# Expert gates spread by DMA and multiplied on GpSimd, the residual added on TensorE, unit-matrix transposes in seven slots a chunk, and new slots

## The diff under test

The bfloat16 split of the gates, the selector and its matmuls are gone. The eight gate rows are written to DRAM once a chunk, each is read back broadcast to 128 partitions into one of two buffers `grow`, and GpSimd multiplies the hidden tile by it. Scale and offset of the first norm are no longer applied to `h1` on GpSimd: TensorE adds the turned, scaled `h1T` with the unit matrix onto the feed-forward result in PSUM (eight more matmuls a chunk), and DVE adds the bias `fb2_s` from there. In seven slots of a chunk TensorE writes four transposes of the unit matrix into the next `hT` bank before it waits for the scan; the real transposes overwrite them. Many slot numbers move by one to four.

```diff
+        S_WARM = (4, 14, 32, 36, 38, 46, 55)
-        S_M1, S_GATE, S_M2 = (6, 8, 11, 13, 14, 16, 18, 20), (27, 35, 36, 39, 43, 45, 46, 49), (52, 52, 56, 58, 60, 62, 63, 67)
+        S_M1, S_GATE, S_M2 = (6, 8, 11, 13, 14, 16, 18, 19), (26, 35, 35, 38, 42, 42, 45, 49), (52, 52, 56, 58, 60, 62, 65, 67)
...
# sync engine (DMA issue), new
+            def gates(c):
+                yield STEPS * c + S_GT[1] + 1
+                w.wait_ge(s_gTf, c + 1)
+                w.wait_ge(s_mg, E * (c - 1))
+                eng.dma_start(g_dram[c % 2], gTf[0:E, :]).then_inc(s_gdram, 16)
+                for ex in range(E):
+                    yield STEPS * c + S_GATE[ex] - 2
+                    i = E * c + ex
+                    w.wait_ge(s_gdram, 16 * (c + 1))
+                    w.wait_ge(s_mg, i - 1)
+                    eng.dma_start(grow[i % 2][:, :], g_dram[c % 2, ex:ex + 1, :].to_broadcast([P, T])).then_inc(s_grow[i % 2], 16)
...
# TensorE
+            def keep_busy(bank, n):
+
+                for k in range(n):
+                    pe.transpose(bank[:, k % G * P:(k % G + 1) * P], ident[:, :], ident[:, :])
+
             def turn(i):
                 q, j = divmod(i, J)
+                if (i + G) % STEPS in S_WARM:
+                    w.wait_ge(s_sum, i - NHT + 1)
+                    keep_busy(hT[i % NHT], G)
                 w.wait_ge(s_scan, G * (q + 1))
                 w.wait_ge(s_sum, i - NHT + 1)
...
                     for m in range(F):
                         t = pe.matmul(post_bank(c, j - j % 2)[:, j % 2 * DM:(j % 2 + 1) * DM], fT[:, m, j * P:(j + 1) * P],
-                                      f2_s[:, m, :], start=(m == 0), stop=(m == F - 1))
+                                      f2_s[:, m, :], start=(m == 0), stop=False)
+                    for k in range(K):
+                        t = pe.matmul(post_bank(c, j - j % 2)[:, j % 2 * DM + k * P:j % 2 * DM + (k + 1) * P], h1T[:, k, j * P:(j + 1) * P],
+                                      ident[:, :], start=False, stop=(k == K - 1))
...
-                for ex in range(E):
-                    yield at + S_GATE[ex]
-                    if ex:
-                        w.wait_ge(s_mg, E * c + ex)
-                    else:
-                        w.wait_ge(s_gTf, c + 1)
-                    pe.matmul(moe_ps[:, :], sel[:, ex, :], gT[:, :], start=True, stop=True).then_inc(s_gbc, 1)
...
# VectorE
-                    w.wait_ge(s_aff, 6 * c + 4)
                     w.wait_ge(s_h1tr, K * (c + 1))
-                    dve.tensor_tensor(h1[:, 2 * r:2 * r + 2, :], h1[:, 2 * r:2 * r + 2, :],
-                                      post_bank(c, 2 * r)[:, :].rearrange("p (j d) -> p j d", j=2), ALU.add).then_inc(s_hres, 1)
+                    w.wait_ge(s_hn, 2 * c + 1)
+                    w.wait_ge(s_wrest, N_WREST)
+                    dve.tensor_tensor(h1[:, 2 * r:2 * r + 2, :], post_bank(c, 2 * r)[:, :].rearrange("p (j d) -> p j d", j=2),
+                                      fb2_s[:, :].unsqueeze(1).to_broadcast([P, 2, DM]), ALU.add).then_inc(s_hres, 1)
...
-                for ex in range(E):
-                    yield at + S_GATE[ex] + 1
-                    w.wait_ge(s_gelu, 2 * c + ex // (E // 2) + 1)
-                    w.wait_ge(s_gbc, E * c + ex + 1)
-                    dve.tensor_tensor(hid[:, ex, :], hid[:, ex, :], moe_ps[:, :], ALU.mult).then_inc(s_mg, 1)
...
# GpSimd
-                for r in range(2):
-                    yield at + 37 + r
-                    w.wait_ge(s_h1tr, K * (c + 1))
-                    w.wait_ge(s_b1, 1)
-                    pool.tensor_tensor(h1[:, 2 * r:2 * r + 2, :], h1[:, 2 * r:2 * r + 2, :],
-                                       ln1_s[:, 0:1, :].to_broadcast([P, 2, DM]), ALU.mult).then_inc(s_aff, 1)
-                for r in range(2):
-                    yield at + 36 + r
-                    w.wait_ge(s_aff, 6 * c + r + 1)
-                    pool.tensor_tensor(h1[:, 2 * r:2 * r + 2, :], h1[:, 2 * r:2 * r + 2, :],
-                                       ln1_s[:, 1:2, :].to_broadcast([P, 2, DM]), ALU.add).then_inc(s_aff, 1)
...
+                for ex in range(E):
+                    yield at + S_GATE[ex]
+                    i = E * c + ex
+                    w.wait_ge(s_gelu, 2 * c + ex // (E // 2) + 1)
+                    w.wait_ge(s_grow[i % 2], 16 * (i // 2 + 1))
+                    pool.tensor_tensor(hid[:, ex, :], hid[:, ex, :], grow[i % 2][:, :], ALU.mult).then_inc(s_mg, 1)
```

More of the change, by code:

```diff
@@ L39, in go, with build_block @@
             self.due = next(self.pieces, NEVER)
-def build_block(nc: bass.Bass, x, win, wconv, bconv, wx, wdt, alog, dvec, wout, ln1, ln1_rows, f1, fb1, f2,
-                ln2, ln2_b, m1, mb1, m2, mb2, cent, wroute, ident_in, identb_in, sel_in, out):
+def build_block(nc: bass.Bass, x, win, wconv, bconv, wx, wdt, alog, dvec, wout, fb2, ln1_rows, f1, fb1, f2,
+                ln2, ln2_b, m1, mb1, m2, mb2, cent, wroute, ident_in, out):
     B, L, DM = x.shape
@@ L65, in build_block @@
     b_dram = nc.dram_tensor("b_rows", [2, DS, T], F32).ap()
+    g_dram = nc.dram_tensor("g_rows", [2, E, T], F32).ap()
     out_c = out.rearrange("b (h j p) d -> (b h) p j d", j=J, p=P)
@@ L87, in build_block @@
         wout_s = sb("wout_s", [P, G, DM])
-        ln1_s = sb("ln1_s", [P, 3, DM])
+        fb2_s = sb("fb2_s", [P, DM])
         ln1_col = sb("ln1_col", [P, 2, K])
@@ L127, in build_block @@
         gate = sb("gate", [P, J, E])
-        grem = sb("grem", [P, J, E])
-        gsp = sb("gsp", [P, J, SW], BF16)
-        gT = sb("gT", [SW, T], BF16)
+        grow = [sb(f"grow{i}", [P, T]) for i in range(2)]
         gTf = sb("gTf", [E + 1, T])
@@ L156, in build_block @@
         s_bdram, s_bbc = sem("bdram"), [sem(f"bbc{i}") for i in range(NBB)]
-        N_WFIRST, N_WREST = 12 * 16, 10 * 16
+        s_grow = [sem(f"grow{i}") for i in range(2)]
+        N_WFIRST, N_WREST = 10 * 16, 10 * 16
         s_ms, s_neg, s_css, s_csn, s_csp, s_nega, s_dskip, s_wrc = (
             sem(n) for n in ("ms", "neg", "css", "csn", "csp", "nega", "dskip", "wrc"))
-        N_MS = 4
-        s_b1 = sem("b1")
+        N_MS = 3
         s_bu, s_dA, s_scan, s_carry, s_hT, s_sum = (
@@ L177, in build_block @@
              "f1mm", "fT", "f2mm", "resid", "last"))
-        (s_ginv, s_gl, s_gtop, s_gmask, s_gd, s_gex, s_gem, s_gsum, s_gate, s_gsp, s_gtr, s_gT, s_gttr, s_gTf, s_m1mm, s_m1ev, s_gelu, s_gbc, s_mg, s_m2mm,
+        (s_ginv, s_gl, s_gtop, s_gmask, s_gd, s_gex, s_gem, s_gsum, s_gate, s_gttr, s_gTf, s_gdram, s_m1mm, s_m1ev, s_gelu, s_mg, s_m2mm,
          s_fin) = (sem(n) for n in (
-             "ginv", "gl", "gtop", "gmask", "gd", "gex", "gem", "gsum", "gate", "gsp", "gtr", "gT", "gttr", "gTf", "m1mm", "m1ev", "gelu", "gbc", "mg",
+             "ginv", "gl", "gtop", "gmask", "gd", "gex", "gem", "gsum", "gate", "gttr", "gTf", "gdram", "m1mm", "m1ev", "gelu", "mg",
              "m2mm", "fin"))
@@ L291, in pre @@
                 if c > 2:
-                    yield STEPS * (c - 2) + 46
+                    yield STEPS * (c - 2) + 47
                     w.wait_ge(s_hres, 4 * (c - 2) - 2)
                     load_x(c)
-                yield STEPS * (c - 1) + 36
+                yield STEPS * (c - 1) + 38
                 w.wait_ge(s_brows, c + 1)
@@ L300, in attn @@
             def attn(c):
-                yield STEPS * (c + 1) + 66
+                yield STEPS * (c + 1) + 69
                 w.wait_ge(s_resid, 2 * c + 2)
@@ L317, in moe @@
                     eng.dma_start(m1w[i % NM1][:, :, :], m1[ex]).then_inc(s_m1w[i % NM1], 16)
-            weave(FIRST, [Stream(rest())] + [Stream(f(c)) for c in range(NC) for f in (attn, moe, pre)], main)
+            weave(FIRST, [Stream(rest())] + [Stream(f(c)) for c in range(NC) for f in (attn, gates, moe, pre)], main)
             w.wait_ge(s_out, 16 * (NC + 1))
@@ L340, in pre @@
                 for k in range(K):
-                    yield at - 1 + 2 * k
+                    yield at + 1 + 2 * k
                     w.wait_ge(s_xn, c + 1)
@@ L378, in pre @@
                     elif g % 2 == 0:
-                        yield at + 30 + g
+                        yield at + 29 + g
                     w.wait_ge(s_xs, xs_done(c, g))
@@ L512, in moe @@
                     t.then_inc(s_m1mm, 1)
-                yield at + 22
+                yield at + S_GT[1] - 1
                 w.wait_ge(s_m1ev, E * (c + 1))
[L515 to L521, removed]
+                w.wait_ge(s_gate, c + 1)
                 for j in range(J):
@@ L605, in pre @@
                 for r in range(2):
-                    yield at - 6 + r - early(c)
+                    yield at - 8 + r - early(c)
                     w.wait_ge(s_x[b], 16 * (c // 3 + 1))
@@ L685, in attn @@
                                       xn[b][:, 2 * r:2 * r + 2, :], ALU.add).then_inc(s_hres, 1)
-                yield from stats(2 * c, (at + 27, at + 27, at + 28))
+                yield from stats(2 * c, (at + 26, at + 25, at + 27))
```

(72 more changed lines are left out.)

21 lines of the change are left out of this document (5 added, 16 removed).

## What the kernel has to compute

```python
xn  = layernorm(x)
# branch 1
xs, z = split(xn @ in_proj.T);  xs = silu(conv(xs) + conv_b)
dt_r, Bm, Cm = split(xs @ x_proj.T);  dt = softplus(dt_r @ dt_proj.T + dt_b)
h_t = exp(dt * A) * h_{t-1} + dt * Bm * xs          # 512 channels x 16 states
y   = (sum_n h * Cm + D * xs) * silu(z)
h   = ln(y @ out_proj.T + xn, ln1_w, ln1_b)
f   = leaky_relu(h @ ffn_w1.T + b1) @ ffn_w2.T + ffn_b2
a   = ln(f + h, ln2_w, ln2_b)
# branch 2
gates = top2_softmax(cosine(xn, centroids) + xn @ w_route)
m   = sum_e gates[e] * (gelu(xn @ w1[e] + b1[e]) @ w2[e] + b2[e])
out = x + a + m
```

## The kernel as it stood

| what | value |
|---|---|
| time, median of 3 runs | 2392.78 us (2390.34 to 2394.11) |
| time of the profiled execution | 2392.94 us |
| its span | 2391.2 us |
| mean granted TensorE clock | 0.927 |
| busy: DVE, PE, POOL, ACT | 94%, 86%, 70%, 63% |
| chain that ended last, by engine | DVE 38%, PE 25%, POOL 16%, issue 15%, ACT 5% |
| DMA moved | 116.05 MB, mean 49 GB/s |

### Its profile

One profiled execution on the slowest core, in us unless ns is written; L12 is line 12 of the kernel. 1 busy time (PEld: TensorE's weight loads), 2 busy tenths in 40 slices (PEclk: granted clock), 3 DMA queues, 4 the chain that ended last, 5 costly groups with the idle time before them and its releaser, 6 DMA issues.

```text
span 2391.2 us, 28868 instructions
## 1 busy us (share of the span) xinstructions
PE 2060.2 (86%) x9410; PEld 1327.3 (56%) x9410; DVE 2238.6 (94%) x3005; ACT 1501.7 (63%) x2183; POOL 1680.8 (70%) x1413
## 2 busy tenths in 40 slices
PE   6789897988989799897988989799898988989786
PEld 3356464654647456464655647456464654646554
DVE  4899999999999999999999999999999999999992
ACT  5656757657576666757667576666757657576641
POOL 3567686776867677686776867687686776878662
PEclk8879899999989999899998989999998998989898
DMA  4111111121111111111121111111111121111100
GB/s 144 45 32 40 45 47 46 41 66 41 52 42 54 48 41 58 48 48 43 41 67 41 54 41 53 49 41 58 49 48 41 41 67 41 52 42 49 44 28 13
DMA packets 85162, 116.05 MB, mean 49 GB/s; under 512 B 8898, under 2 KB 51283, under 8 KB 84884
## 3 DMA queue, kind: packets, MB, share of 16 engines
q1 hardware_dynamic: 85012, 114.21, 15.5%
HBM read 105.27 MB, written 8.91 MB: 48 GB/s over the span
## 4 chain that ended last, share of the span: by engine, by line
DVE 38%; PE 25%; POOL 16%; issue 15%; ACT 5%; DVEq 0%; SPq 0%; DMA 0%; POOLq 0%; ACTq 0%
DVE hrows L567 19%; DVE y L579 11%; POOL bu L928 9%; PE hT L330 5%; PE moe_ps L543 5%; PE side_ps L486 3%; PE side_ps L431 3%; PE side_ps L495 3%; DVE hid L729 2%; PE pre_ps L372 2%; DVE pre_ps L642 2%; POOL y L1016 2%; PE pre_ps L390 2%; POOL hres L1033 1%; ACT pre_ps L785 1%
## 5 line engine op out<-in xcount | busy, mean ns | idle before, releaser
L928 POOL TENSOR_TENSOR bu<-xs,bbc 128x1024 f32<-128x1024 f32 x512 | 1204.6, 2356 | 366.2 <-DVE hrows L567 316.3
L749 ACT ACTIVATE dA_ps<-dt,alog_s 128x512 f32<-128x512 f32 x1008 | 688.8, 688 | 717.5 <-DVE hrows L567 713.3
L330 PE MATMUL hT<-ident,hrows 128*128 128x128 f32 x4096 | 647.5, 291 | 202.1 <-DVE y L579 201.0
L579 DVE SCALAR_TENSOR_TENSOR y<-hT,cT,y 128x512 f32<-128x512 f32 x1024 | 745.5, 728 | 55.4 <-PE hT L330 52.8
L330 PEld LDWEIGHTS hT<-ident,hrows 128*128 128x128 f32 x4096 | 498.6, 148 | 508.6 <-DVE y L579 268.2
L567 DVE TENSOR_TENSOR_SCAN hrows<-dA_ps,carry,bu 128x512 f32<-128x512 f32 x504 | 641.3, 1272 | 0.0
L567 DVE TENSOR_TENSOR_SCAN hrows<-dA_ps,bu 128x512 f32<-128x512 f32 x504 | 610.7, 1212 | 3.4 <-ACT dA_ps L749 1.6
L510 PE MATMUL moe_ps<-xnT,m1w 128*128 128x512 f32 x512 | 244.9, 601 | 22.7 <-ACT hid L898 22.7
L543 PE MATMUL moe_ps<-m2w,hid 128*128 128x256 f32 x1024 | 247.7, 388 | 0.0
L543 PEld LDWEIGHTS moe_ps<-m2w,hid 128*128 128x128 f32 x1024 | 186.7, 191 | 42.3 <-issue 21.2
L372 PE MATMUL pre_ps<-xnT,win_s 128*128 128x512 f32 x244 | 141.3, 709 | 17.1 <-DVE glog L621 16.3
(11 more groups left out here) (185 smaller groups left out, 2423.7 us busy)
## 6 DMA issues: line engine op xcount, KB each, us to landing
bbc<-b_rows SPq DMA_DIRECT2D x256, 256.0 KB, 3.2
m1w<-in_m SPq DMA_DIRECT2D x128, 128.0 KB, 2.0
xn<-in_x SPq DMA_DIRECT2D x16, 512.0 KB, 4.9
xres<-in_x SPq DMA_DIRECT2D x16, 512.0 KB, 5.3
out_y<-hres SPq DMA_DIRECT2D x15, 512.0 KB, 4.3
win_s<-in_win SPq DMA_DIRECT2D x1, 1024.0 KB
f_s<-in_f SPq DMA_DIRECT2D x2, 512.0 KB
m2w<-in_m SPq DMA_DIRECT2D x8, 128.0 KB, 5.8
```

What stands on the lines that cost most here:

```text
L330: t = pe.transpose(hT[i % NHT][:, g * P:(g + 1) * P], hrows[:, (q * G + g) % NH, j * P:(j + 1) * P], ident[:, :])
L579: dve.scalar_tensor_tensor(out=y[c % 2][:, j, :], in0=hT[i % NHT][:, :], scalar=cT[c % 2][:, j, n:n + 1], in1=y[c % 2][:, j, :], op0=ALU.m ...
L749: act.activation(dA_tile(s), dt[c % 2][:, g, :], ACT.Exp, scale=nega[:, g, n:n + 1]).then_inc(s_dA, 1)
L928: pool.tensor_tensor(bu[i % NBU][:, :, :], xs[c % 2][:, 2 * half:2 * half + 2, :], bbc[q % NBB][:, :].unsqueeze(1).to_broadcast([P, 2, T]) ...
```

## On the chip

Run time went down by 3.2%.

| | before | after |
|---|---|---|
| time, median | 2391.56 us (2389.79 to 2394.11, 4 runs) | 2312.32 us (2311.59 to 2322.91, 4 runs) |
| span of the profiled execution | 2391.2 us | 2321.1 us |
| VectorE busy / not busy in it | 2238.6 / 152.6 us | 2163.0 / 158.1 us |
| mean granted TensorE clock in it | 0.927 | 0.937 |

The ratio after to before is 0.9675, 95% interval 0.9648 to 0.9701. Measured again in a later set of runs it was 0.9708 (0.9684 to 0.9731). The profiled execution of the changed kernel was its longest, some 10 us over the median. The time of the kernel before differed by up to 0.4% from one set of runs to the next, so kernels are compared as ratios to the kernel before, run beside them on the same chip, and directly only within a set.

What follows compares the result with a forecast made beforehand. The prediction took VectorE to bound the kernel, busy 2238.6 of 2391.2 us. A saving of 94 us, to 2298 us, plus 12 us of new waits gave 2310 us, with a range of 2290 to 2338 us.

Steps and rivals of the forecast that it cites:

- a saving on VectorE of 94 us: On VectorE: 128 gate multiplies of 674 ns, 86.3 us, and 8.2 us waiting on the selector matmul go; -94 us.
- 12 us of new waits: VectorE waiting for a bank where TensorE's added work falls in crowded slots, together with late gates: +12 us.
- The others wait for VectorE: Where the gates lie, VectorE waited 0.2 us in 90 us; GpSimd's input products waited 12.8 us, TensorE's transposes 11.9 us.
- the 8.2 us that the prediction counted for it: VectorE's wait on the selector matmul before its gate multiplies, 8.2 us, taken away by the change.
- a term that the prediction named and did not price: On TensorE: the selector matmuls go; no time was put on this.
- the first term: VectorE's saving from the gate multiplies and their wait on the selector matmul: -94 us, to 2298 us.
- TensorE's additions: On TensorE: 128 residual matmuls, 20 us, and 448 unit-matrix transposes, 71 us; part meets a waiting TensorE and costs nothing.
- the second is larger: The second term: VectorE's new waits for a bank, with late gates, put at +12 us.
- GpSimd had room: GpSimd gains 128 multiplies, 162 us, loses 80 us of scale and offset, ending near 1760 us, some 76%.
- about 94 us of TensorE's 202 us of waiting go with the shorter span: TensorE waited 202 us before its transposes; about 94 us of that was to go as the span shortens.
- A clock that falls less often may give a few back: On the clock: falling less often, it may give back a few us; not sized further.
- The rival: Scan starves every chunk, TensorE's queue fills: +112 us against -94, about 2410 us; slower by over 0.2% given 0.03.

## Afterwards

### Why the prediction was right

The forecast was 2310 us, from a saving on VectorE of 94 us and 12 us of new waits; measured were 2312.32 us against 2391.56, ratio 0.9675 (0.9648 to 0.9701). The total is right, and in part by luck: the saving and the new waits both came out smaller than forecast, by an estimate given below, and cancel; and only part of the gain hangs on VectorE's work, on which the forecast rested.

**The main cause: the gate multiplies left VectorE and their selector path left TensorE.** With this part alone, in the old order of work, the kernel took 2341.41 us against 2400.46 for the kernel before on the same chip, a ratio of 0.9752, some three quarters of the gain; VectorE's busy time fell from 2238.6 to 2168.3 us. With the new order of work as well, and none of the additions on TensorE, it was 0.9635. How the gain divides between the multiplies and the selector path is not shown: no run removed one without the other. The new order without the gates' part gave nothing (1.0009): VectorE stood idle 18.1 us less, but the one scan a chunk that reads its decay tile from SBUF now met a GpSimd operation and took 24.9 us more over the run. In the full change all but one of the 16 keep their length (20.4 us for all, 19.9 before). So the gates carry the gain, and the new order added to it only together with them; that the lengthened scans alone kept it from doing so by itself is argued, not shown.

**"The others wait for VectorE" was true and not the whole.** The prediction took VectorE as the one limit and its saving nearly at full worth. When 128 operations of the same shape were put back on VectorE in the changed kernel, its busy time rose by 73.2 us, but the ratio only from about 0.97 (0.9675 and 0.9708 in two sets of runs) to 0.9785: its time without work fell from 158.1 to 117.0 us. So in the changed kernel VectorE is the limit by a small margin only: it waits 11.6 us for ScalarE's decay tiles (1.6 before) and 13.5 us for the TensorE transposes before it can copy the turned C rows `cT` out of PSUM (nearly none before). That the sum came out all the same is owed to the rest of the change. Against the kernel with the new slots alone (span 2388.6 us) the one with VectorE's time put back (2353.2 us), measured in another set of runs and with TensorE's two additions in it, is 35.4 us shorter at the same number of VectorE instructions: 17.5 us less without work, of which 14.9 us are the wait for the selector matmul that it no longer has, and 17.9 us less busy, of which 16.3 us are the scans from SBUF that meet GpSimd for a shorter time. This points to the selector path as worth taking away for itself, by more than the 8.2 us that the prediction counted for it; it is not shown separately. On TensorE its matmuls had taken 51.4 us, a term that the prediction named and did not price.

**The saving was sized by durations, not by busy time.** 128 x 674 ns is 86.3 us; VectorE's busy time fell by 75.6 us. Neighbouring VectorE instructions overlap in the trace, by (86.3 - 75.6) / 128 = 0.08 us for each that went; in the timeline of the kernel before, a scan that starts at 1105.75 us and takes 1.27 us is followed by an instruction that starts at 1106.94, 0.08 us before the scan's end.

**The sum, counted twice.** The forecast was -94 + 12 = -82 us. In the profiled executions VectorE's busy time gave -75.6 us and its time without work +5.5 us, -70.1 together; but that execution of the changed kernel took 2322.91 us, and the medians differ by 79.2 us. VectorE's busy time was 2163.0 us in two profiled executions of it, so an estimate for the medians is: a saving of 75.6 + 8.2 = 83.8 us where 94 was forecast, and 83.8 - 79.2 = 4.6 us of new waits where 12 was forecast. The two errors cancel. The second count is by kernels on one chip in a later set: the gates' part with the new order took 90.0 us off (2392.55 to 2302.53 us), and TensorE's additions put 17.0 us back (2319.53). There the first term, though with the new order in it, is near the forecast and the second is larger. The counts differ because the changed kernel took 2312.32 us in one set and 2319.53 in the other.

**GpSimd had room, as forecast.** It was put at about 1760 us and 76%; measured are 1753.2 us and 76%. The multiplies took 172.7 us against 162 forecast, because a few took longer than the rest (mean 1360, median 1275, longest 2306 ns): they start just after a VectorE scan that reads two SBUF tiles, and are held until it ends (one begun 0.05 us after such a scan took 2.30 us). The gate rows landed 3.5 us after their issue and no multiply waited for one.

**TensorE's additions: one was sized right, one at half, and where they cost was open.** The unit transposes took 71.1 us (71 forecast). The residual matmuls took 38.9 us against 20: a float32 matmul of 128x128 leaves two records (256 for 128 matmuls), a transpose one, and the price was taken from the transpose. The forecast also let about 94 us of TensorE's 202 us of waiting go with the shorter span. It did not go: before the transposes and the unit transposes in front of them TensorE still waited 178.4 + 19.0 us, and its busy time fell from 2060.2 to 2026.9 us, the selector matmuls having gone. That part of the additions would meet an idle TensorE and the rest show as waits of VectorE fits the runs: some 110 us of work cost less than 20. On one chip the full change took 2319.53 us and the same kernel without both additions 2302.53, so together they cost 17 us, over the 12 us forecast for all new waits. What either costs alone is not shown: as ratios to the kernel before, with neither it was 0.9635, with the residual on TensorE alone 0.9596, with the unit transposes alone 0.9558, from two sets of runs. The residual is seen in the 14 waits of about 1 us before the `cT` copy: in the full change with it on GpSimd again they fell from 13.5 to 1.4 us and the kernel took 2295.42 us, although GpSimd was 77 us busier. The unit transposes are seen in the wait for `hT`: 48.3 us in the full change, 34.4 us in the one without them, which took 2303.43 us.

**"A clock that falls less often may give a few back" is borne out only in the clock.** On one chip the granted clock of the timed runs was 0.935 to 0.939 with both additions and 0.929 to 0.933 without, and the kernel with them was slower. In another set of runs the kernel with the unit transposes and without the residual ran at 0.940 to 0.947 and took 2295.42 us; that with the residual and without them ran at 0.936 to 0.938 and took 2303.43. Whether the unit transposes pay by themselves, with the residual on GpSimd, stays open. The ratios 0.9558 with them and 0.9635 without, at clocks of 0.940 to 0.947 and 0.929 to 0.933, speak for it, but that pair was not run side by side.

**The rival** (GpSimd's in-order list held up by transfers and GELU, the scan starved) did not come: in the changed kernel VectorE waited 1.5 us in all for the input products `bu` that GpSimd makes, as before.

### What to carry to other kernels

Where one engine is busy 94% of the time and another 86%, an operation taken from the first may be worth its price only until the next engine is reached; put the time back in an experiment to see how much of it really counts. Give the work to an engine that has time to spare where the work stands: here GpSimd, 70% busy, took 128 multiplies at twice VectorE's price for a gain, while eight small matmuls a chunk on TensorE, which waits 202 us before its transposes but not in the slots where these stand, held up a 0.2 us copy by 1 us in 14 of 16 chunks. Run additions one by one and together: here neither was shown to cost anything alone, and together they cost 17 us. A new order of work is to be tried again after each move (alone it was worth nothing here, with the gates moved 1.2%), and its trace read for instructions that grew longer, not only for waits.

### What the runs showed of the hardware that was not expected

- One VectorE scan with both tiles in SBUF took 2.88 us instead of 1.28 us when a GpSimd operation of 2.35 us had started 0.56 us before it; started 0.03 us ahead of a GpSimd operation of 1.02 us it kept its 1.28 us, and that operation took 2.07 us. In the kernel with the new slots alone this hit 15 of 16 chunks and ate 24.9 us, more than the 18.1 us by which VectorE's idle time shrank. Scans with the decay tile in PSUM stayed at 1.28 us or less.
- A float32 128x128 matmul onto a bank leaves two TensorE records of 274 ns mean; a float32 transpose of 128x128 leaves one, of 282 ns mean.
- A gate row spread to 128 partitions (256 KB) landed 3.5 us after its issue, beside 33.5 MB more traffic in all; the transfers of the same size that bring the B rows (`bbc`) went from 3.2 to 3.3 us.
- The mean granted TensorE clock of one kernel differed between sets of runs, and its time with it: 0.927 for the kernel before where it took 2392.94 us, 0.921 to 0.924 where its median was 2400.46 us.
